# Self attention: shared-bank tasks at other places of the step order, and the output copy between two exponentials

**Trace summary.** How to read it: one execution, slowest core, us unless ns; L and a number is a source line. 1 busy time by engine, 2 the same in 40 slices (tenths; PEclk the granted TensorE clock), 3 DMA queues, 4 the chain that set the end, 5 groups by cost and what they waited for, 6 DMA issues and landing times. The chain is left out here.

```text
span 1382.6 us, 23751 instructions
## 1 busy us (share of the span) xinstructions
PE 1160.2 (84%) x6564; PEld 727.2 (53%) x6565; DVE 904.5 (65%) x1999; ACT 673.4 (49%) x1465; POOL 313.2 (23%) x563
## 2 busy tenths in 40 slices
PE   4899999999999999984888998999736947999980
PEld 2344545454545454531456555566525736888860
DVE  4878777777777777701777766666566744666655
ACT  2266666666666666550555655555413423444430
POOL 1001010101001010003432123300007882444440
PEclk9699999999999999996999999999958988999995
DMA  4323232323232322102112321222388872333329
GB/s 118 68 41 77 60 77 66 75 68 72 61 85 62 84 62 62 40 31 82 47 61 93 108 70 67 91 77 78 110 242 299 263 218 81 102 98 100 98 79 362
DMA packets 111478, 139.38 MB, mean 101 GB/s; under 512 B 14529, under 2 KB 92097, under 8 KB 111425
## 3 DMA queue, kind: packets, MB, share of 16 engines
q1 hardware_dynamic: 102592, 116.50, 30.6%
q0 software_dynamic: 6528, 17.90, 3.3%
q10 hardware_dynamic: 2304, 4.33, 0.8%
HBM read 69.80 MB, written 45.30 MB: 83 GB/s over the span
## 5 line engine op out<-in xcount | busy, mean ns | idle before, releaser
L489 DVE TENSOR_REDUCE xa_row_max<-xa_ps_s 128x1 f32<-128x512 f32 x512 | 329.4, 686 | 140.1 <-PE xa_ps_s L600 138.9
L386 ACT ACTIVATE xa_probs<-xa_ps_t 128x512 f32<-128x512 f32 x512 | 285.2, 596 | 182.8 <-PE xa_ps_t L611 181.6
L600 PE MATMUL xa_ps_s<-xa_k_slab,xa_q_slab 96*128 96x512 f32 x512 | 247.5, 489 | 15.6 <-DVE xa_row_max L489 7.9
L611 PE MATMUL xa_ps_t<-xa_q_slab,xa_k_slab 100*128 100x512 f32 x512 | 210.4, 414 | 3.3 <-ACT xa_probs L386 3.3
L600 PEld LDWEIGHTS xa_ps_s<-xa_k_slab,xa_q_slab 96*128 96x128 f32 x512 | 99.8, 195 | 178.6 <-DVE xa_row_max L489 151.2
L1034 DVE TENSOR_REDUCE sa_neg_max<-sa_ps_s 128x1 f32<-128x512 f32 x128 | 82.4, 685 | 87.9 <-PE sa_ps_s L1174 87.9
L623 PE MATMUL xa_ps_o<-xa_probs,xa_v_aug 128*32 128x512 f32 x1024 | 136.4, 604 | 1.1 <-ACT xa_probs L386 0.9
L611 PEld LDWEIGHTS xa_ps_t<-xa_q_slab,xa_k_slab 100*128 100x128 f32 x512 | 97.0, 191 | 27.8 <-ACT xa_probs L386 15.3
L309 POOL TENSOR_TENSOR xa_tick<-xa_tick 128x1 f32<-128x1 f32 x40 | 7.7, 192 | 451.1 <-PE xa_ps_o L623 373.1
L982 ACT ACTIVATE sa_probs<-sa_ps_s,sa_neg_max 128x512 f32<-128x512 f32 x128 | 87.3, 692 | 3.0 <-DVE sa_neg_max L1034 3.0
L1146 PEld LDWEIGHTS sa_ps_p<-sa_ident,sa_probs 128*128 128x128 f32 x512 | 55.5, 141 | 49.7 <-issue 34.8
(11 more groups left out here) (204 smaller groups left out, 2260.4 us busy)
## 6 DMA issues: line engine op xcount, KB each, us to landing
mo_x_rows<-rows_x_scratch SPq DMA_DIRECT2D x72, 129.0 KB, 2.1
xa_k_slab<-xa_k_hi SPq DMA_DIRECT2D x128, 64.0 KB, 2.4
xa_q_slab<-xa_q_hi SPq DMA_DIRECT2D x64, 128.0 KB, 2.3
mo_x_rows<-x_tok_scratch SPq DMA_DIRECT2D x16, 512.0 KB, 6.2
mo_stage<-in_w13T SPq DMA_DIRECT2D x9, 512.0 KB, 5.4
xa_xt<-in_x SPq DMA_DIRECT2D x8, 512.0 KB, 3.4
xa_k_slab<-xa_k_lo SPq DMA_DIRECT2D x64, 64.0 KB, 2.3
xa_q_slab<-xa_q_lo SPq DMA_DIRECT2D x32, 128.0 KB, 2.4
```

What stands on the lines that cost most here:

```text
L386: act.activation(probs[:, i % 8, :], ps_t[:, i % T_BANKS, :], ACT.Exp, scale=DK ** -0.5).then_inc(exp_done, 1)
L489: dve.tensor_reduce(row_max[:, par, t, c:c + 1], ps_s[:, i % S_BANKS, :], AX.X, ALU.max).then_inc(max_done, 1)
L600: pe.matmul(ps_s[:, i % S_BANKS, :], q_slab[0:96, 2 * p + c // 2, t * P:(t + 1) * P], k_slab[0:96, HP * p + c, :], start=True, stop=True). ...
L611: pe.matmul(ps_t[:, i % T_BANKS, :], k_slab[0:100, HP * p + h, c * P:(c + 1) * P], q_slab[0:100, 2 * p + h // 2, :], start=True, stop=True ...
```

**Timings so far.**

| What | Value |
|---|---|
| the profiled execution | 1384.47 us, its span 1382.6 us |
| tasks of the shared bank, first to last start | 641.6 to 1004.6 us of the span |
| stretch 786 to 828 us: PE, DVE, ACT busy | 37.86, 28.52, 22.85 us of 42.00 |
| granted TensorE clock in that stretch | 1.00 |
| `ps_m` turns of input rows, first start to last start | 641.6 to 919.8 us |
| `ps_m` output projection, first start to last start | 706.6 to 992.2 us |

**Task.**

```python
nx = _rmsnorm(X, g1)                       # X: layernormed rows
Q = (nx @ Wq.T).reshape(B, S, H, dk).transpose(0, 2, 1, 3)
Kc = nx @ Wkc.T
Vc = nx @ Wvc.T
scores = jnp.einsum('bhsd,btd->bhst', Q, Kc) * scale
attn = jax.nn.softmax(scores, axis=-1)
out = jnp.einsum('bhst,btd->bhsd', attn, Vc)
out = out.transpose(0, 2, 1, 3).reshape(B, S, d) @ Wo.T
X = X + out
nx = _rmsnorm(X, g2)
logits = nx.reshape(-1, d) @ Wr.T + expert_bias
```

**Patch.** In the table of tasks X0, W0, Q0, Q1, Y0, Y1 and L stand at another place, V, X1, W1 and K where they stood; the order among tasks is unchanged. The copy of finished output on ScalarE, which stood behind the tasks of steps 0 and 4, is made between that step's two exponentials.

```diff
-        TASKS = {(0, "B"): ["V"], (1, "A"): ["X0"], (1, "B"): ["X1"], (2, "A"): ["W0"], (2, "B"): ["W1"],
-                 (3, "B"): ["Q0"], (4, "C"): ["K"], (5, "B"): ["Q1"], (6, "A"): ["Y0"],
-                 (6, "B"): ["Y1"], (7, "B"): ["L"]}
+        TASKS = {(0, "B"): ["V"], (0, "C"): ["X0"], (1, "B"): ["X1"], (1, "C"): ["W0"], (2, "B"): ["W1"],
+                 (3, "C"): ["Q0"], (4, "C"): ["K"], (5, "C"): ["Q1"], (6, "B"): ["Y0"],
+                 (7, "A"): ["Y1"], (7, "C"): ["L"]}
...
-            def exponentials(b, u):
+            def exponentials(b, u, between=None):
                 g, v = unit(b, u, 2), (u + 2) % UNITS
                 for a in range(2):
+                    if a == 1 and between:
+                        copy_o(*between)
                     act.wait_ge(max_done, 2 * g + a + 1)
...
+                    between = (b - 1, 1) if u == 0 and lo < 0 else (b, 0) if u == 4 and lo <= 0 <= hi else None
                     if live(u, 2, lo, hi):
-                        exponentials(b, u)
+                        exponentials(b, u, between)
+                    elif between:
+                        copy_o(*between)
                     for place in "ABC":
                         for t in tasks(b, u, place, lo, hi):
                             task(*t)
-                    if u == 0 and lo < 0:
-                        copy_o(b - 1, 1)
-                    if u == 4 and lo <= 0 <= hi:
-                        copy_o(b, 0)
```

**Predicted.** TensorE was taken to set the pace in the self attention, its waits shrinking by 2.4 + 1.0 - 1.4 - 0.3, about 1.7 us a batch, or 12 us over seven batches' worth: 1375 us, range 1369 to 1384.

**Outcome.** The edit saved 1.1% of the run time.

The changed kernel took 1370.8 us (median of 6 runs, 1370.07 to 1375.67) beside 1386.9 us before: a ratio of 0.9892 with a 95% interval of 0.9873 to 0.9912, so 12.2 to 17.6 us less (1386.9 times one minus the bounds). It is faster, by 1.1%, and the interval lies clear of 1.

A forecast was written before the change was run, and what follows sets the result against it.

The forecast's parts named there:

- its sum: Self attention, TensorE's waits per steady batch: 2.4 + 1.0 - 1.4 - 0.3, about 1.7 us less.
- The output copy's wait: Weighting of values: TensorE's 1.0 us wait for ScalarE's copy of finished output would end.
- The second turn of the input rows and that of the experts' rows: TensorE's waits for the first turn's copy, 0.7 us in each pair, would end with other turns put between.
- The query product's wait: Q0, moved behind the scores, would wait 0.6 to 0.7 us for VectorE's addition instead of 1.7.
- The second output product: Would newly wait about 1.4 us, as VectorE adds the first product only after step 2's copy and scaling.
- The first input turn: Would newly wait an estimated 0.3 us for the values' copy, delayed by the output copy between the exponentials.
- TensorE's own work stays as it is: Self attention: TensorE's work would not change, only its waits.
- The gain a batch was multiplied by seven: Whole stage: about 1.7 us a batch over seven batches' worth gives 12 us.
- the strongest way to a slower end: ScalarE's copies held up 1.3 us in two steps a batch, outweighing the gain: 1394 us; slower by over 0.5%: 0.08.

**Why the time fell, and by more than was forecast.**

The main cause: TensorE sets the pace of the self attention, and it waits less. A middle batch, from one turn of the values (V) to the next, takes 41.05 instead of 43.10 us because TensorE idles 2.59 instead of 4.14 us in it and needs 0.50 us less for the same matmuls. Both halves of the change carry it: moving the output copy between the exponentials, alone, brought the batch to 42.05 us and the kernel to 0.9952 of its time; the new places of the tasks, alone, brought them to 41.96 us and 0.9956. The 0.50 us of busy time go nearly all with the tasks: their places alone took 0.42 off it, the output copy alone 0.06.

The forecast was 1375 us with a range of 1369 to 1384; measured were 1370.8 us. By its sum the waits would shrink by 1.7 us a batch and nothing else would change; they shrank by 1.55, and the busy time by 0.50 on top. Point by point:

- The output copy's wait of 1.0 us would end, since the copy no longer stands behind the key copies. Right: with this half alone 43.10 became 42.05 us.
- The second turn of the input rows and that of the experts' rows would no longer wait, 0.7 us each. Right: both waits are gone from the middle batches.
- The query product's wait would fall from 1.7 to 0.6 or 0.7 us. It fell to 0.82. The addition that it waits for ended 3.94 us behind the turn of that step (794.59 to 798.53), against 3.76 us before, as VectorE's two scalings in between took 1.26 instead of 1.06 us; no run shows why.
- The second output product would newly wait 1.4 us, as VectorE adds the first one's result only behind that step's copy and scaling. Right, 1.35 us, and this is what the change gave back: with that product alone returned behind the turn of step 2 the wait was 0.5 us and the batch 39.94 us. The forecast put the end of that addition at 3.4 to 3.7 us behind the turn; the rows that it names for this give 3.76, and for the step after. In the changed kernel it came at 3.35 us (788.20 to 791.55), and TensorE was ready at 2.06. The next product starts 0.06 us after the addition ends. By the Trainium skill, PSUM — Partial Sum Buffer, section "PSUM bank collisions raise a hardware error", the chip does not arbitrate when TensorE writes a bank that another engine reads at that time, and raises an error, so this wait for the reader has to stay; no run here left it out.
- The first input turn would newly wait 0.3 us. It waits 0.4 us in four of the batches, and in the others not at all; with the tasks' new places alone it waited in none of the middle batches. In the middle batches that wait, ScalarE began its copy of the last probabilities ahead of V 0.7 us before V started (779.42 and 780.11 us in one), in the others 1.0 to 1.1 us before it (738.33 and 739.41), and the output copy and the values' copy stand behind that one. Why it is later in some batches stays open.
- "TensorE's own work stays as it is" is the term that was mis-sized: taken as 0, it measured 0.50 us a batch in the other direction. The first query product (Q0) took 1.92 us from start to start with scores behind it (802.53 to 804.45) and 1.82 with a turn behind it (798.59 to 800.41). With only the second query product and the logits moved ahead of turns in the kernel before, the batch went from 43.10 to 42.92 us. The forecast kept the matmuls' costs whatever came next to them.
- The gain a batch was multiplied by seven, and nothing was put down for the ends of the stage. The sum came near by luck, as errors of opposite sign partly cancel. The seven intervals V to V shrank by 14.3 us in sum, 293.46 to 279.16, and not by 12. The head of the stage gained 0.9, but the last batch, which has no input turns, queries or keys whose waits could end, paid the new 1.35 us and grew by 1.6. That leaves 13.6 us, against the 12 forecast. The medians are 16 us apart, with an interval from 12.2 to 17.6, so they cannot be told from 13.6; what else may lie in them is open.
- As the strongest way to a slower end, ScalarE's copies would come 1.3 us late behind the key, query and square work in two steps of each batch. A delay came, the cost did not: after Q0, ScalarE, busy with the query copy and the squares, began to copy the next turn's probabilities 1.64 us behind the turn's start (802.05 against 800.41), where before it was 0.69 (806.20 against 805.51), but no TensorE wait in that batch is put down to it.

**What to carry to other kernels.**

When tasks share one PSUM bank, distance between them in TensorE's order pays only where the reader's own program order reaches the read-out within it. It paid for the pairs of turns, 0.7 us each; the output product that was moved ahead of its reader's other duties in a step only made the next product wait longer. Walk each reader's list for that step before moving a producer, and copy finished output at the first point where it is ready rather than behind work that itself waits for TensorE. In a software-pipelined stage compare whole periods between two marks of a trace; here they resolved 0.2 us a batch where medians of ten runs did not. Look at all periods of a trace first, and compare those that are alike.

**What the runs showed of the hardware.**

The cost of a matmul group depends on what follows: a 4-matmul query product took 1.82 us from start to start ahead of transposes and 1.91 to 1.92 ahead of score matmuls, at a granted clock of 1.00. These rows follow the query product that starts at 802.53 us before and at 798.59 us after. The trace does not say why they differ.

```profile
804.45 0.69 PE L1174 MATMUL sa_ps_s<-sa_kv,sa_q 64*128 64x512 f32 x1
...
800.41 1.04 PE L1147 MATMUL sa_ps_p<-sa_ident,sa_probs 128*128 128x128 f32 x8
```

The granted clock fell once in the middle of the steady stage, in two of the six traces. In the kernel before with the second query product and the logits moved ahead of turns, a batch took 44.56 us instead of 42.92. Timeline and windows view there:

```profile
888.46 3.59 PE L1112 MATMUL sa_ps_m<-sa_xnT,sa_wq 128*128 128x512 f32 x4 [1.71 <-DVE sa_x L1053]
```

```profile
888.40:892.00 3.60, 3.54 (x6) 1.00 (x6) 0.01 (x1) 0.00 (x0) 0.34 (x1) 0.54 0.43 146
```

After an idle of 1.71 us the product took 3.59 instead of 1.98 us, at a granted clock of 0.54, close to the lower of the two levels (1.2 of 2.4 GHz). In the other middle batches the same idle ahead of the same product cost no clock.

The kernel with the new place of the output copy alone had one such batch too (43.67 instead of 42.05 us, clock 0.96 over it), but at another place. TensorE had waited for nothing since 858.41 us when a turn of probabilities and the weighing behind it took 1.88 and 1.92 us instead of 1.09 each, at a granted clock of 0.50 from 866 to 868 us:

```profile
865.04 1.88 PE L1147 MATMUL sa_ps_p<-sa_ident,sa_probs 128*128 128x128 f32 x8
866.85 1.92 PE L1161 MATMUL sa_ps_o<-sa_pT,sa_values 128*64 128x128 f32 x16
```

Each drop cost 1.6 us, which is more than most terms disputed here. The Trainium skill, TensorE: Matmul & The Clock Gate, section "Part 1: The HAM clock gate (the "warmup" mystery)", says that the gate follows how busy the engine has been of late. The drop behind the idle of 1.71 us fits it. The other does not, as TensorE was busy in all of the 6.63 us before it. No run here explains either of them, nor why they came in so few of the equal batches. At the end of the stage, too, the kernel with the tasks' places alone ran at 0.50 from 984 to 987 us, where the kernel before had full clock in the same output product.
